# Six modulation rows of an adaLN transformer block: four of them moved from VectorE in the projections to TensorE in attention

## The chip, the cores and the metric

The kernel runs on the 8 cores of one Trainium2 chip; each core owns 256 of the 2048 tokens and computes keys and values of all tokens itself. No core waits for another. The metric is the device time of the slowest core, in microseconds (us).

## The reference, cut to what matters

```python
mod = (silu(c) @ wmod).reshape(1, 6, 1, -1)          # c: (1, 1024), wmod: (1024, 6 * 1024)
sa, ca, ga, sb, cb, gb = (mod[:, i] for i in range(6))
ga = (2 * (ga >= 0) - 1) * maximum(abs(ga), 0.25)
gb = (2 * (gb >= 0) - 1) * maximum(abs(gb), 0.25)
h = layernorm(x) * (1 + ca) + sa                     # x: (1, 2048, 1024)
q, k, v = h @ Wq, h @ Wk, h @ Wv                     # 32 query heads, 8 key heads, head size 32; rope on q and k
x = x + ga * (causal_attention(q, k, v) @ Wo)
h = layernorm(x) * (1 + cb) + sb
...                                                  # top-1 of 8 experts, rank 16
x = x + gb * expert_output(h)
```

Parts ca and sa of the modulation are needed before the first projection can be finished. Parts ga, gb, sb and cb are needed only for the output projection and behind it.

## The kernel before, in words

Each engine has its own program, written out by hand, and the engines meet at semaphores. No scheduler reorders anything: what stands behind a waiting instruction on its engine waits too. All matrix products of the kernel are in fp32 or in pairs of fp32r parts (a leading part "hi" and a rest "lo").

**Modulation.** `modulate(i)` multiplies one loaded tile of 128 rows of the transposed modulation matrix (512 KB, ring of 3, loaded by SyncE in `load_mod`) with the row silu(c) on VectorE and sums along the row; one call makes 128 of the 6144 values. There are 48 calls (`MODS`): 16 for ca and sa ahead of everything else, then 3 ahead of the first chunk, 6 per chunk of 512 tokens, the rest between the pieces of the query projection, and 3 in the steps 8, 9 and 10 of attention (`MOD_STEPS`).

**Projections.** There are four chunks of 512 tokens. For each TensorE runs `keys(n)` (96 matmuls, `turn_stats(n)` in the middle of it), `finish_keys`, and four times `values` and `finish_values`. `turn_stats(n)` waits for `st_ready`, the last write of VectorE's `norms(n)` (L813), which needs the statistics of four tiles of x loaded as rows (`load_rows`, ring of 3). Then come `queries(0)` to `queries(3)`, with `query_bias_part` (L1208: matmuls of 32 weight columns in four column strips). ScalarE makes the hi parts, VectorE or GpSimd the lo parts.

**Attention.** It has 8 groups of 14 steps (112 steps; a step is 128 keys, or two or three narrow blocks). `scores(t)` goes to PSUM banks 0 to 3, ScalarE takes the exponential, `weigh_values` follows three steps later, and GpSimd adds probabilities. The row maxima of the next groups are computed ahead: `max_unit` (L1331) fills bank 4 or 5 in turn on TensorE, `take_max` (L873, L877) reads it on VectorE, and a unit may start only when the unit two before it has been read. `MAX_AFTER[t]` is the list of units in step t. Per group VectorE also multiplies one tile of Wo (128 x 1024) by the gate row (L1050, in step 9 of the group), ScalarE makes its hi part (L720) and GpSimd its lo part (L1200). In group 7 the output projection `project` (L1457) begins; behind attention come its rest, the second norm and the experts.

## Time and profile before

| what | value |
|---|---|
| median of 2 runs | 468.6 us (468.33 to 468.86) |
| profiled execution, its own time | 466.12 us |
| its span on the slowest core (core 0) | 464.0 us |
| spans of the other cores | 450.8 to 462.9 us |
| TensorE busy, share of the span | 377.5 us, 81% |
| VectorE busy | 326.4 us, 70% |
| ScalarE busy | 161.8 us, 35% |
| GpSimd busy | 207.0 us, 45% |

The span is the time from the first to the last instruction of core 0; 2.1 us of the execution lie around it. Busy shares are averages over stages that differ: the projections end and attention begins at 259.88 us, and attention ends at 433.7 us.

### The profile page before, as it was taken

The page shows a single profiled execution, that of the slowest core. Times are in us where ns is not written, and L with a number is a line of the kernel's source. Part 1 is how long each engine was busy: PE and PEld are TensorE (multiplying, and loading weights), DVE is VectorE, ACT ScalarE, POOL GpSimd, SP SyncE. Part 2 cuts the span into 40 slices and gives each one's busy share as a digit, 9 for nine tenths or more (in the row PEclk, how much of TensorE's full clock was granted, in tenths as well). Part 3 has the DMA queues.
Part 4 walks back from the last instruction along what each step waited for, and adds up shares of the span by engine and source line. Part 5 has one row for each costly group of instructions (what it writes and reads, how often), then busy time and mean ns, then how long its engine had stood idle before and what let it go on. Part 6 is the DMA issues. An engine that isn't in the chain of part 4 may idle for free.

```text
span 464.0 us, 8383 instructions; the slowest of 8 cores (450.8 to 464.0 us)
## 1 busy us (share of the span) xinstructions
PE 377.5 (81%) x3369; PEld 269.1 (58%) x3369; DVE 326.4 (70%) x549; ACT 161.8 (35%) x273; POOL 207.0 (45%) x141
## 2 busy tenths in 40 slices
PE   3019634999859968989589979999999999999996
PEld 3017602878728835868366646565655656577873
DVE  2768756998589776976575888778877877830275
ACT  2132302051133133061320444556455555554321
POOL 1415600355355341341110293959595857788200
PEclk9999857699959968988976998999999999999999
DMA  7898998699878939887693224450505041010202
GB/s 166 292 272 253 302 308 275 173 296 240 256 228 251 246 113 287 198 256 247 165 280 91 92 92 108 137 147 3 150 2 148 16 136 45 7 48 0 93 0 90
DMA packets 29798, 75.50 MB, mean 163 GB/s; under 512 B 3632, under 2 KB 13120, under 8 KB 28864
## 3 DMA queue, kind: packets, MB, share of 16 engines
q1 hardware_dynamic: 27024, 65.02, 45.9%
q0 software_dynamic: 2736, 9.96, 9.6%
q8 instruction: 26, 0.43, 0.4%
q14 instruction: 12, 0.10, 0.1%
HBM read 67.59 MB, written 7.35 MB: 162 GB/s over the span
## 4 chain that ended last, share of the span: by engine, by line
PE 34%; DVE 18%; DMA 11%; issue 3%; ACT 1%; SPq 1%; POOL 0%; DVEq 0%
PE psum_banks L1331 9%; PE psum_banks L1351 6%; PE psum_banks L1374 6%; PE psum_banks L1457 5%; DMA wmod_ring<-in_wmod_t 5%; DVE products L760 4%; DVE part_max L873 3%; DMA q_stack<-q_split 2%; DMA x_rows<-in_x_rows 2%; DVE wo_raw L1050 2%; PE psum_banks L1389 2%; PE psum_banks L1334 1%; DVE split_ring L765 1%; DVE rotated_lo L857 1%; PE psum_banks L1237 1%
## 5 line engine op out<-in xcount | busy, mean ns | idle before, releaser
L708 ACT ACTIVATE probs<-psum_banks 128x1024 f32<-128x1024 f32 (+6 forms) x112 | 76.2, 688 | 96.8 <-PE psum_banks L1355 89.3
L873 DVE TENSOR_REDUCE part_max<-psum_banks 128x1 f32<-128x512 f32 x128 | 85.1, 685 | 31.2 <-PE psum_banks L1334 20.3
L760 DVE CUSTOM_DVE_ANT_0 products<-wmod_ring,c_rows 128x1024 f32<-128x1024 f32 x48 | 85.1, 1772 | 29.0 <-DMA wmod_ring<-in_wmod_t 26.8
L1194 POOL TENSOR_TENSOR prob_sums<-prob_sums,probs 128x896 f32<-128x896 f32 (+4 forms) x40 | 81.0, 2024 | 6.0 <-ACT probs L708 0.4
L1331 PE MATMUL psum_banks<-k_stack,q_by_sub 96*128 96x512 f32 (+1 forms) x160 | 71.9, 474 | 12.1 <-DVE part_max L877 4.6
L1237 PE MATMUL psum_banks<-split_ring,w_kv 128*128 128x512 f32 x192 | 51.2, 426 | 24.6 <-DVE w_kv L765 24.3
L1145 POOL TENSOR_TENSOR rotated<-c_wide 128x256 f32<-128x256 f32 x12 | 13.6, 1134 | 117.4 <-DVE c_wide L852 86.8
L1128 POOL TENSOR_TENSOR split_ring<-raw_ring,split_ring 128x1024 fp32r<-128x1024 f32 x16 | 40.3, 2518 | 56.1 <-ACT split_ring L586 56.1
L1237 PEld LDWEIGHTS psum_banks<-split_ring,w_kv 128*128 128x128 f32 x192 | 39.1, 208 | 35.3 <-issue 25.4
L1351 PE MATMUL psum_banks<-q_stack,k_stack 97*128 97x512 f32 (+4 forms) x192 | 58.4, 374 | 0.5 <-ACT probs L708 0.5
L1237 PE MATMUL psum_banks<-w_kv,split_ring 128*128 128x256 f32 x384 | 52.8, 297 | 0.0
L1237 PEld LDWEIGHTS psum_banks<-w_kv,split_ring 128*128 128x128 f32 x384 | 49.8, 203 | 3.4 <-issue 2.2
L1331 PEld LDWEIGHTS psum_banks<-k_stack,q_by_sub 96*128 96x128 f32 x160 | 31.5, 201 | 26.2 <-DVE part_max L873 12.7
L1374 PE MATMUL psum_banks<-probs,v_all 128*32 128x256 f32 (+15 forms) x1024 | 41.8, 287 | 0.0
L1351 PEld LDWEIGHTS psum_banks<-q_stack,k_stack 97*128 97x128 f32 x192 | 34.2, 194 | 11.7 <-issue 6.5
L1237 PE MATMUL psum_banks<-x_own,split_ring 128*128 128x256 f32 x192 | 32.8, 329 | 2.1 <-DVE split_ring L765 2.1
L1237 PEld LDWEIGHTS psum_banks<-x_own,split_ring 128*128 128x128 f32 x192 | 30.2, 231 | 5.9 <-issue 2.8
L889 DVE RECIPROCAL o_rec<-psum_banks 128x64 f32<-128x64 f32 x32 | 16.5, 534 | 22.7 <-PE psum_banks L1394 22.7
L622 ACT ACTIVATE rotated_hi<-rotated 128x512 fp32r<-128x512 f32 x12 | 7.6, 630 | 70.2 <-POOL rotated L1146 70.2
L1374 PEld LDWEIGHTS psum_banks<-probs,v_all 128*32 128x32 f32 x1024 | 23.1, 110 | 12.7 <-issue 6.3
L1355 PE MATMUL psum_banks<-masks_bf 128*128 128x32 bf16 (+1 forms) x192 | 26.7, 191 | 0.0
L586 ACT ACTIVATE split_ring<-raw_ring 128x1024 fp32r<-128x1024 f32 x16 | 16.5, 1055 | 24.2 <-DMA raw_ring<-in_x_t 24.2
(144 smaller groups left out, 521.2 us busy)
## 6 DMA issues: line engine op xcount, KB each, us to landing
wmod_ring<-in_wmod_t SPq DMA_DIRECT2D x48, 512.0 KB, 7.6
raw_ring<-in_x_t POOLq DMA_DIRECT2D x16, 512.0 KB, 8.2
x_rows<-in_x_rows SPq DMA_DIRECT2D x16, 512.0 KB, 10.1
k_stack<-k_split SPq DMA_DIRECT2D x8, 512.0 KB, 5.3
wo_raw<-in_wo SPq DMA_DIRECT2D x8, 512.0 KB, 6.2
raw_ring<-in_wq SPq DMA_DIRECT2D x5, 512.0 KB, 5.4
v_all<-in_wkv SPq DMA_DIRECT2D x4, 512.0 KB, 12.9
trig<-in_trig SPq DMA_DIRECT2D x8, 256.0 KB, 10.0
```

Source lines behind the costliest of these rows:

```text
L586: nc.scalar.activation(split[:, q % SPLIT_RING, 0], raw[:, q % RAW_RING], ACT.Copy).then_inc(hi_done, 1)
L708: nc.scalar.activation(dst, src, ACT.Exp, scale=SCORE_SCALE).then_inc(prob_ready, 1)
L760: nc.vector.tensor_tensor_reduce(junk[:], wm[:, i % MOD_RING], c_bc[:], 1.0, 0.0, ALU.mult, ALU.add, accum_out=mod[:, m:m + 1]).then_inc(w ...
L873: ins = nc.vector.tensor_reduce(part_max[:, s, key:key + 1], bank, op=ALU.max, axis=AX.X)
L1128: nc.gpsimd.tensor_tensor(split[:, q % SPLIT_RING, 1], raw[:, q % RAW_RING], split[:, q % SPLIT_RING, 0].bitcast(F32), ALU.subtract).then_ ...
L1194: nc.gpsimd.tensor_tensor(acc[:, :, kb * OWNB:], first, tile(kb), ALU.add).then_inc(sum_added, 1)
L1237: last = nc.tensor.matmul(dst, lhs(l, kt), rhs(r, kt), start=first and i == 0, stop=False)
L1331: last = nc.tensor.matmul(bank[:, col:col + n], q_sub[g % 2][:, s], ks[v][0:STACK, key:key + n], start=True, stop=not diagonal)
L1351: nc.tensor.matmul(dst, ks[v][:, kb * P:(kb + 1) * P], qs[v][:, j:j + per_bank, OWN - w:], start=True, stop=False)
L1355: last = nc.tensor.matmul(dst, ident_b, mask, start=False, stop=True)
L1374: last = nc.tensor.matmul(psum[j * HD:(j + 1) * HD, bank, OWN - w:OWN], v_all[:, kb, g * HD:(g + 1) * HD], probs[:, t % NP, at + j * w:at ...
L1457: last = nc.tensor.matmul(psum[:, PROJ_BANK[t] + half], l[:, g, rows], r[:, g, cols], start=g == 0 and i == 0, stop=g == KVH - 1 and i == 2)
```

## The change

Parts ca and sa stay as they were. The other four parts are no longer made with `modulate`; they are loaded as 8 half rows ("late rows", 2 MB each, ring of 2) by ScalarE's DMA queue during attention. For each half row TensorE runs 8 matmuls with silu(c) padded with zeros to 32 columns as weights (a `ROW` unit), VectorE copies the 128x512 result (L919 of the new kernel), TensorE turns it into four columns of the modulation table by 4 matmuls against a column of ones (a `COLUMN` unit, two steps later), and VectorE copies these. `ROW` and `COLUMN` units stand in the list of maxima units and use their two banks. The gate values are computed in step 33, the gate row is turned in step 34. The 8 tiles of Wo are multiplied by the gate row two per group in groups 3 to 6 instead of one per group, from a ring of 2.

```diff
-MOD_ORDER = [part * KT + kt for part in (CA, SA, GA, GB, SB, CB) for kt in range(KT)]
-MOD_GATES = 4 * KT
-
-MOD_STEPS = [8, 9, 10]
-MOD_LATE = len(MOD_STEPS)
-MOD_FIRST = 2 * KT
-MOD_PER_CHUNK = 6
+MOD_ORDER = [part * KT + kt for part in (CA, SA) for kt in range(KT)]
+MOD_FIRST = len(MOD_ORDER)
 MOD_RING = 3
+
+LATE_PARTS = [GA, GB, SB, CB]
+LATE_ROWS = 2 * len(LATE_PARTS)
+LATE_SLOTS = 2
+ROW_AT = [16, 20, 26, 30, 36, 42, 48, 54]
+COLUMN_LAG = 2
+GATES_AT, GATE_ROW_AT = 33, 34
+FFN_SCALE_AT = ROW_AT[-1] + COLUMN_LAG + 1
+LATE_LOAD_AT = {6: [0, 1], **{ROW_AT[j] + 2: [j + LATE_SLOTS] for j in range(LATE_ROWS - LATE_SLOTS)}}
...
-GATE_AT, GATE_FIRST = 9, 12
-WO_AT, WO_FIRST = 11, 13
+WO_RING = 2
+WO_GATE_AT = {45: 0, 51: 1, 59: 2, 65: 3, 73: 4, 79: 5, 87: 6, 93: 7}
+WO_HI_AT = {t + 2: i for t, i in WO_GATE_AT.items()}
...
+            t = len(out)
+            at = (len(todo) + 1) // 2
+            if t in ROW_AT:
+                todo.insert(at, (ROW, ROW_AT.index(t)))
+            if t - COLUMN_LAG in ROW_AT:
+                todo.insert(at, (COLUMN, ROW_AT.index(t - COLUMN_LAG)))
+            if t == GATE_ROW_AT:
+                todo.insert(at, (GATE_ROW, 0))
...
+            def load_late(j):
+
+                if j >= LATE_SLOTS:
+                    late_row_made(act, j - LATE_SLOTS)
+                act.dma_start(wm_late[:, j % LATE_SLOTS], io["wmod_late"][j]).then_inc(late_loaded[j % LATE_SLOTS], 16)
...
+                if t in LATE_LOAD_AT:
+                    if t == 6:
                         projections_over(act)
-                    act.wait_ge(wo_gated, g + 1)
-                    nc.scalar.activation(wo_hi[:, g], wo_raw[:], ACT.Copy).then_inc(wo_hi_ready, 1)
+                    for j in LATE_LOAD_AT[t]:
+                        load_late(j)
...
+                if g == ROW:
+                    nc.vector.tensor_copy(late_row[:, m % 2], bank).then_inc(rows_copied, 1)
+                    return
+                if g == COLUMN:
+                    column = LATE_PARTS[m // 2] * KT + m % 2 * (KT // 2)
+                    nc.vector.tensor_copy(mod[:, column:column + KT // 2], bank[:, 0:KT // 2]).then_inc(columns_copied, 1)
+                    return
...
+                if g == ROW:
+                    pe.wait_ge(c_pad_ready, 1)
+                    pe.wait_ge(late_loaded[m % LATE_SLOTS], 16 * (m // LATE_SLOTS + 1))
+                    for kk in range(KT):
+                        col = kk % 4 * HD
+                        last = nc.tensor.matmul(bank[col:col + HD], c_pad[:, kk], wm_late[:, m % LATE_SLOTS, kk], start=kk < 4, stop=kk >= KT - 4)
+                    last.then_inc(max_ready, 1)
+                    return
+                if g == COLUMN:
+                    pe.wait_ge(rows_copied, m + 1)
+                    for i in range(KT // 2):
+                        last = nc.tensor.matmul(bank[:, i:i + 1], late_row[:, m % 2, i * P:(i + 1) * P], ones[:, 0:1], start=True, stop=True)
+                    last.then_inc(max_ready, 1)
+                    return
```

SyncE's queue, behind the loads for chunk 1 and up to the loads of Wq. Before (L431 loads a modulation tile, L435 a tile of x rows, L450 stores rotated keys, L440 loads rope tables):

```order
L435 DMA x_rows<-in_x_rows 128x1024 x3
L450 DMA k_split<-rotated_hi 128x2x256
L450 DMA k_split<-rotated_lo 128x2x256
L431 DMA wmod_ring<-in_wmod_t 128x1024
L435 DMA x_rows<-in_x_rows 128x1024
L450 DMA k_split<-rotated_hi 128x2x256
L450 DMA k_split<-rotated_lo 128x2x256
L431 DMA wmod_ring<-in_wmod_t 128x1024 x5
L440 DMA trig<-in_trig 128x2x256 x2
L435 DMA x_rows<-in_x_rows 128x1024
```

The same stretch of the changed kernel (L474 x rows, L489 stores, L479 rope tables):

```order
L474 DMA x_rows<-in_x_rows 128x1024 x3
L489 DMA k_split<-rotated_hi 128x2x256
L489 DMA k_split<-rotated_lo 128x2x256
L474 DMA x_rows<-in_x_rows 128x1024
L489 DMA k_split<-rotated_hi 128x2x256
L489 DMA k_split<-rotated_lo 128x2x256
L479 DMA trig<-in_trig 128x2x256 x2
L474 DMA x_rows<-in_x_rows 128x1024
```

The modulation loads, 6 per chunk, are gone from between the other loads and stores.

TensorE's steps 16 to 17 (group 1) before: L1331 is a maxima unit, L1374 and L1389 weigh values and sums.

```order
L1331 MATMUL psum_banks<-k_stack,q_by_sub 128x512
L1374 MATMUL psum_banks<-probs,v_all 32x64 x4
L1374 MATMUL psum_banks<-probs,v_all 32x48 x4
L1374 MATMUL psum_banks<-probs,v_all 32x32 x4
L1389 MATMUL psum_banks<-probs,ones_sum 32x64 x4
```

The same place of the changed kernel, where bias_weights is the name of the tile that now holds the padded silu(c):

```order
L1415 MATMUL psum_banks<-k_stack,q_by_sub 128x512
L1393 MATMUL psum_banks<-wmod_late,bias_weights 32x512 x8
L1458 MATMUL psum_banks<-probs,v_all 32x64 x4
L1458 MATMUL psum_banks<-probs,v_all 32x48 x4
L1458 MATMUL psum_banks<-probs,v_all 32x32 x4
L1473 MATMUL psum_banks<-probs,ones_sum 32x64 x4
```

The first of eight `ROW` units stands in the middle of TensorE's stream, behind a maxima unit and ahead of the values that ScalarE's probabilities already allow.

ScalarE's steps 4 to 7 of attention in the changed kernel (L755 exponentials, L678 the copy of the queries for the maxima of group 2); before, the two loads are not there:

```order
L755 ACTIVATE probs<-psum_banks 128x768
L755 ACTIVATE probs<-psum_banks 128x704
L755 ACTIVATE probs<-psum_banks 128x640
L678 ACTIVATE q_by_sub<-q_stack 96x1024
L684 DMA wmod_late<-in_wmod_late 128x4096 x2
L755 ACTIVATE probs<-psum_banks 128x576
```

ScalarE issues the first two late loads in step 6, behind a wait for the end of all projections, and the exponential of step 7 stands behind them.

## Rows read from the trace of the kernel before

**Rows 1.** Spans and granted TensorE clock of two cores

```profile
core 0: 464.0 us, clock 0.919
core 6: 450.8 us, clock 0.930
```

**Rows 2.** TensorE by stage, core 0: busy (instructions), clock, DMA share, GB/s

```profile
106.34:144.55 38.21, 31.11 (x167) 0.87 0.85 251
144.55:184.36 39.81, 34.15 (x180) 0.87 0.73 219
199.47:222.31 22.84, 19.78 (x119) 0.85 0.78 244
...
236.93:259.88 22.95, 19.97 (x87) 0.78 0.48 118
```

**Rows 3.** Attention, all engines by stretch: PE, PEld, DVE, ACT, POOL busy

```profile
259.88:283.64 23.76, 19.68 (x182) 12.50 (x182) 20.80 (x33) 10.94 (x17) 15.06 (x9) 0.93 0.25 89
...
305.90:327.40 21.50, 20.36 (x286) 12.90 (x286) 16.53 (x27) 11.74 (x18) 15.48 (x10) 1.00 0.31 82
259.88:433.68 173.80, 162.63 (x2276) 105.05 (x2275) 120.66 (x189) 90.86 (x134) 125.50 (x73) 0.99 0.27 75
```

**Rows 4.** TensorE in order of time around the waits inside two chunks

```profile
120.48 5.73 PE L1237 MATMUL psum_banks<-split_ring,w_kv 128*128 128x512 f32 x24
133.31 0.79 PE L1230 MATMUL psum_banks<-identity,rstd_wide 128*128 128x128 f32 x2 [7.10 <-DVE rstd_wide L813]
...
138.29 6.33 PE L1237 MATMUL psum_banks<-split_ring,w_kv 128*128 128x512 f32 x24
...
168.66 0.80 PE L1230 MATMUL psum_banks<-identity,rstd_wide 128*128 128x128 f32 x2 [4.24 <-DVE rstd_wide L813]
```

**Rows 5.** What VectorE waited for ahead of the first wait in rows 4

```profile
129.05 0.69 DVE L789 BATCH_NORM_STATS2 ln_stats<-x_rows 128x6 f32<-128x512 f32 x1 [6.28 <-DMA x_rows<-in_x_rows]
```

**Rows 6.** What SyncE's queue waited for: total, times, longest

```profile
SPq L431 <- DVE modulation L760: 91.5, 31, 11.8
```

**Rows 7.** TensorE in order of time, query projection

```profile
204.19 2.97 PE L1237 MATMUL psum_banks<-x_own,split_ring 128*128 128x256 f32 x12 [2.08 <-DVE split_ring L765]
...
231.48 0.60 PE L1331 MATMUL psum_banks<-k_stack,q_by_sub 96*128 96x512 f32 x1 [3.31 <-ACT q_by_sub L637]
```

**Rows 8.** TensorE: matmuls of 32 weight columns, in order of time

```profile
212.54 1.06 PE L1208 MATMUL psum_banks<-raw_ring,bias_weights 128*32 128x512 f32 x8
...
292.21 1.04 PE L1374 MATMUL psum_banks<-probs,v_all 128*32 128x256 f32 x16
```

**Rows 9.** TensorE: narrow matmuls in order of time, and a wait behind Wo

```profile
322.90 0.28 PE L1351 MATMUL psum_banks<-q_stack,k_stack 97*128 97x64 f32 x1
323.01 0.21 PE L1355 MATMUL psum_banks<-masks_bf 128*128 128x64 bf16 x1
...
323.56 0.49 PE L1331 MATMUL psum_banks<-k_stack,q_by_sub 96*128 96x512 f32 x1 [0.34 <-DVE part_max L877]
```

**Rows 10.** TensorE: loads of 128 weight columns (count, busy, mean ns)

```profile
L1505 PEld LDWEIGHTS psum_banks<-down,h_turned 128*128 128x128 f32 x32 | 4.5, 188 | 0.8 <-ACT h_turned L731 0.3
```

**Rows 11.** VectorE: a maxima unit read (busy, mean ns)

```profile
L873 DVE TENSOR_REDUCE part_max<-psum_banks 128x1 f32<-128x512 f32 x128 | 85.1, 685 | 31.2 <-PE psum_banks L1334 20.3 <-PE psum_banks L1331 8.8
```

**Rows 12.** VectorE: a tile of Wo times the gate row (ns min/median/max)

```profile
L1050 DVE TENSOR_TENSOR wo_raw<-wo_raw,gate_rows_bc x8: 1207/2053/2757, 282.2 to 416.8; 128x1024 f32<-128x1024 f32 x8
```

**Rows 13.** TensorE in order of time, first group

```profile
279.14 0.54 PE L1331 MATMUL psum_banks<-k_stack,q_by_sub 96*128 96x512 f32 x1 [2.87 <-DVE part_max L877]
```

**Rows 14.** DMA issues of 258 to 300 us: KB each, us to landing

```profile
wo_raw<-in_wo SPq DMA_DIRECT2D x2, 512.0 KB, 6.3
...
q_split<-rotated_lo SPq DMA_DIRECT2D x1, 256.0 KB, 2.1
```

**Rows 15.** DMA: all that core 0 moved from 0 to 82 us

```profile
DMA packets 7453, 21.95 MB, mean 268 GB/s; under 512 B 992, under 2 KB 1760, under 8 KB 7451
```

More of the change, by code:

```diff
@@ L150, in wait @@
         self.eng.wait_ge(self.sem, self.n)
+ROW, COLUMN, GATE_ROW = "row", "column", "gate row"
 def score_banks():
@@ L1456, in project @@
                     for i, (l, r) in enumerate(((o_hi, wo_hi), (o_hi, wo_lo), (o_lo, wo_hi))):
[L1457 removed]
+                        last = nc.tensor.matmul(psum[:, PROJ_BANK[t] + half], l[:, g, rows], r(g)[:, cols], start=g == 0 and i == 0,
                                                 stop=g == KVH - 1 and i == 2)
@@ L1582 @@
     x = a["L0_attn_x"].reshape(T, D)
+    parts = a["L0_wmod"].reshape(P, KT, 6, 2, CH)
+    wmod_late = np.stack([parts[:, :, part, half] for part in LATE_PARTS for half in range(2)])
     shared = {
```

189 lines of the change are left out of this document (108 added, 81 removed).

## The prediction, made before the changed kernel ran

> **What bounds the kernel now.** I read the spans of the cores first, then TensorE stage by stage, then what ended each of its waits, and last the durations of what the change adds. All cores do the same amount of work, yet core 6 needs 13.2 us less than core 0 [rows 1]: part of the slowest core's time is waiting that a luckier core does not have. In the table of stages the reader is to see two kernels in one. Until 259.88 us TensorE is often idle (31.11 of 38.21 us busy in the first stretch shown), its clock is below full (0.78 to 0.87) and the DMA engines are busy 0.73 to 0.85 of most of that time [rows 2]. In attention TensorE is busy 162.63 of 173.80 us at clock 0.99, and DMA is busy 0.27 [rows 3]. So the projections are held by loads and by VectorE, attention by TensorE itself. The change takes work from where TensorE waits and gives TensorE work where it does not.
>
> Where do the waits come from? TensorE stands in the middle of `keys(2)` for 7.10 us and of `keys(3)` for 4.24 us, both times for the last write of `norms` [rows 4]. VectorE is late there because a tile of x rows was not in: 6.28 us [rows 5]. Those loads stand in SyncE's queue behind the modulation loads, and that queue waited 91.5 us in all, 31 times, for VectorE to finish a `modulate` so that a slot came free [rows 6]. So one cause has two arms: the modulation's bytes, and its place in two in-order queues.
>
> **The gain in the projections.** 29 `modulate` calls leave VectorE before attention (3 more in it), and all 32 of their loads of 512 KB leave SyncE's queue there.
> First, the two waits. With the modulation gone, VectorE's work between `finish_keys(1)` and `norms(2)` is two rope products, four tiles of statistics and the norm, some 11 us; TensorE has 13.5 us of `values` and half of `keys` (5.73 us [rows 4]) to do in that time, 19 us. Even a load of x rows that takes 6 us longer is covered. I take both waits as gone: 7.10 + 4.24 = 11.3 us.
> Second, the clock. After the wait a pair of small matmuls takes 0.79 us and the eight pairs last from 133.31 to 138.29; the next 24 matmuls take 6.33 us against 5.73 at full clock [rows 4]. The granted clock there is the lower level, 1.2 GHz, and before the wait 2.4. Without the wait the eight pairs take some 3.1 us, so each wait costs another 1.9 + 0.6 = 2.5 us: 5 us for two.
> Third, the query stage. TensorE waits 2.08 us for a VectorE split that stands behind a `modulate`, and 3.31 us for queries that are stored and loaded again while modulation loads run beside them [rows 7]. 5.4 us go. The clock of 0.85 and 0.78 over 22.84 and 22.95 us [rows 2] says that 30% and 44% of them, 17 us, ran at half speed; some of this was idle, I take 10 us of work that halves: 5 us.
> Sum 11.3 + 5 + 5.4 + 5 = 26.7; I take 26, as TensorE reaches other suppliers earlier. Bounds: 13 (only half of the waits go, since x rows have their own ring of 3), and 32 (all the slow clock, and the small waits of the first chunk too). Ahead of the first chunk nothing changes: the 16 first calls stay.
>
> **The cost in attention.** All of this is TensorE's own time unless named.
> ROW units: 8 matmuls of 512 columns with 32 weight columns in four strips. Four such take 1.06 us, and eight of 256 columns 1.04 [rows 8]. Eight of 512 are twice the latter less one drain: 1.9 us, eight units 15.2 us. Bounds 8.5 (all eight in the time of four) and 17.
> COLUMN units: four matmuls of one column, each in two passes, so eight weight loads of 128 columns. A load with a narrow matmul behind it is followed by the next after 0.11 us (322.90 to 323.01) [rows 9]; eight are 0.9 us, eight units 7 us. Upper bound: nothing overlaps, eight times 188 ns [rows 10] = 1.5 us a unit, 12 us. Lower bound half of mine, 3.5. The gate row's transpose is 0.3 us.
> The Trainium skill ("TensorE: Matmul & The Clock Gate", LDWEIGHTS) says that a load takes its columns over 1.2 GHz, 107 ns for 128, whatever the rows. By that figure a unit is 0.85 us and the eight are 6.8 us, which would leave the sum as it is; the row's 188 ns is the span of one load, and the spacing of 0.11 us agrees with the page.
> VectorE copies each row (0.69 us, like a maximum [rows 11]) and each column (0.2). In groups 1 to 3 that is under 3 us more per group, while the Wo product of 2.05 us [rows 12] leaves groups 0 to 2; VectorE has 16.53 of 21.50 us busy [rows 3], and the groups get longer. No cost.
> First group: TensorE waits 2.87 us for maxima whose reads stand behind the three `modulate` calls of steps 8 to 10 [rows 13]. They go, with the slow clock behind them (0.93 of 23.76 us [rows 3]): minus 4.1 us.
> ScalarE: the wait for all projections moves from step 13 to step 6, ahead of the exponential of step 7. What it waits for is a store of 256 KB, which landed 2.1 us after issue [rows 14], about when ScalarE gets there; two issues follow. TensorE uses a step's probabilities three steps later. 0.5 us, from 0 to 2.
> Late loads: ScalarE issues two of 2 MB some 12 us into attention; SyncE adds two tiles of Wo and the expert weights, 2 MB more. The first ROW unit comes at about 25 us. At the 268 GB/s that the loads had in the first 82 us [rows 15], 2 MB are 7.8 us and all 6 MB 23. Shared, the first half row lands at about 25 to 28 us, the second at 35, before its use at 36. Later ones have eight steps, over 13 us. I take 1 us; bounds 0 and 8.
> The Trainium skill ("DMA: Bandwidth & Descriptors", Arbitration) says that a DMA engine takes packets from its queues in turn. By that the first half row gets half of the rate as soon as SyncE's four loads are in, and the wait is up to 3 us instead of 1; no row of this case shows two large loads on two queues with nothing else beside them.
> Wo: two products per group in groups 3 to 6. One now costs TensorE 0.34 us [rows 9]. The second stands in step 3 of a group, where VectorE has under 1 us of slack before the next maximum is due: 1 us each, four times, less what groups 1 and 2 save. 3 us, from 0 to 6. SyncE's order changes too (maxima rows behind the end of projections, gate row in group 2), with five steps or more to spare each time; the tail keeps its work.
> Sum: 15.2 + 7 + 0.3 - 4.1 + 0.5 + 1 + 3 = 22.9 us. Bounds 8 and 42.
>
> **The forecast.** 22.9 - 26 = -3.1 us. The profiled execution took 466.1 us, so 463.0 by its own time; the median of the runs is 2.5 us above it, so 465.5, say 465 us. A measurement of this kernel can tell 2% (9.4 us) from no change: the change gains and loses about the same.
>
> **Rivals.**
> *Late loads hold TensorE (slower).* A load of 512 KB in attention needed 6.3 us to land [rows 14]; if 2 MB on all eight cores at once scale with that, one takes 25 us. Two slots then give a half row per 12.5 us, a little more than the six steps between two ROW units (9.2 us plus 2.8 of added work). The first unit waits 12 us more and the others 0.5 each: 465 + 12 + 4 = 481 us. It decides from the point at which the first 2 MB take more than 13 us. For it: ROW units stand in order in TensorE's stream, and everything waits with them. Against it: the early rate, four times what a single small load shows.
> *The projections stay bound (slower).* The waits for `norms` are those of a ring of three x tiles, whose fourth tile of a chunk can be issued only when the first is read, and only half of the gain comes: 465 + 13 = 478 us. Then the bytes would have left, and not the wait. Against it: SyncE's 91.5 us, and the 19 us of cover.
> *The relief reaches further (faster).* Gain 32 instead of 26, ROW units near 1.5 us because strips overlap (3 us less), and rows that fill some of the 11 us in which TensorE is idle in attention (2 us): 465 - 6 - 3 - 2 = 454 us. For it: clock and idle time of all of the first 260 us hang on the same loads, and the slowest core counts, which has the most to gain. Against it: most of attention's idle time stands behind the turning of maxima, where no new unit is put.
>
> **How the numbers follow.** Forecast 0.53 (457 to 473), late loads 0.13, projections still bound 0.12, relief further 0.22. Faster than 459.2: all of the last and a little of the first, 0.25; slower than 478: most of the first two rivals, 0.19; in between 0.56. The range 453 to 480 holds the forecast, most of the third rival and half of the first two.
>
> **What the profile after would show.** Attention should start near 233 us on core 0 and last some 197 us. In the projections no wait for `rstd_wide` above 1 us, and clock above 0.95 from chunk 1 on. A ROW unit spaced 1.9 us, a COLUMN unit 0.9. No wait of TensorE on a late load above 3 us. Two Wo products per group with about 1 us of TensorE waiting behind the first of the two. The forecast is wrong if attention starts after 245 us, or if the late loads appear among TensorE's waits with more than 8 us, or if a group with two ROW units is longer than 29 us.

## The result, and the profile of the changed kernel

The changed kernel takes 484.2 us against 468.6 (medians of all runs), and it is 1.042 times the kernel before, 95% interval 1.033 to 1.051. The forecast was 465 us, and its range ended at 480, so it was wrong, and on the slow side. (This ratio and all others are of undisturbed runs alone; of e1_gate below only one run in four, at 482.4 us, was undisturbed, so it has no ratio, and its table row is read from a disturbed one.)

I read the changed kernel in the order of the forecast: spans, stages, added units, then waits. The profiled execution took 482.4 us. Spans of three cores, as in [rows 1]:

```profile
core 2: 480.6 us, clock 0.906
core 3: 463.1 us, clock 0.913
core 7: 480.6 us, clock 0.915
```

Core 2 is the one shown below; core 3 does the same work 17.5 us faster. TensorE by stage on core 2, with the stretches of [rows 2] first, and then attention (columns: stretch, length, busy with instructions, granted clock, DMA share, GB/s):

```profile
106.34:144.55 38.21, 38.21 (x240) 1.00 0.70 207
144.55:184.36 39.81, 39.39 (x240) 1.00 0.46 138
...
199.47:222.31 22.84, 18.74 (x90) 0.83 0.65 167
232.50:250.50 18.00, 16.29 (x150) 1.00 0.34 113
250.50:274.50 24.00, 19.34 (x225) 0.79 0.97 289
274.50:296.50 22.00, 21.70 (x308) 1.00 0.78 254
296.50:320.50 24.00, 19.78 (x201) 0.86 0.64 221
...
384.50:412.50 28.00, 25.11 (x244) 0.57 0.13 39
```

The projections did what was forecast in the chunks: both stretches run at full clock and almost without idle time, no wait for `rstd_wide` is left but one of 4.0 us ahead of the first chunk, and attention starts at 232.5 us on core 2, where the slowest core before started it at 259.9 [rows 3]. Compared slowest core with slowest core, the gain was there, and attention lost it and 16 us more. In the last rows above three stretches stand out by their clock: 0.79, 0.86 and 0.57. The reader should also see that in the last of them TensorE is busy for 25.11 of 28.00 us: what is lost there is mostly speed, not time.

The units that the change adds cost what was forecast. A ROW unit and a COLUMN unit in order of time at full clock (against [rows 8, 9]):

```profile
285.30 1.90 PE L1393 MATMUL psum_banks<-wmod_late,bias_weights 128*32 128x512 f32 x16
289.31 1.05 PE L1399 MATMUL psum_banks<-ones_sum,late_rows 128*128 128x1 f32 x8
```

And TensorE waits in three new places. In order of time on core 2 (in brackets the idle time before the instruction, and what ended it):

```profile
256.24 1.22 PE L1435 MATMUL psum_banks<-q_stack,k_stack 97*128 97x512 f32 x2 [3.90 <-DMA q_stack<-neg_max]
...
308.16 0.37 PE L1404 MATMUL psum_banks<-identity,gate_c 128*16 128x128 f32 x1 [3.46 <-DVE gate_c L975]
...
387.39 0.27 PE L1408 MATMUL psum_banks<-identity,q_max 128*8 128x128 f32 x1 [2.96 <-DVE q_max L946]
```

**Splitting attention into three sums.** From the first to the last product with the values I cut the time of every core into slices of 2 us. Idle is the length less TensorE's busy time; clock loss is the sum of busy time times (1 - clock); work is what remains, TensorE's time at full clock. Medians over the eight cores of one profiled execution, with the extremes for the clock loss; all later tables are made this way:

| kernel | start | length | work | idle | clock loss |
|---|---|---|---|---|---|
| before | 258 | 166.9 | 154.6 | 10.4 | 1.7 (1.6 to 3.4) |
| after | 237 | 209.5 | 174.1 | 18.6 | 15.2 (8.9 to 20.9) |

So attention grew by 42.6 us: 19.5 of work, 8.2 of idle time and 13.5 of clock. The forecast had 22.5 for the units, and for idle time and clock together less than 1. The median start came 21.7 us earlier.

The split between work and clock is not exact. All eight cores of the changed kernel do the same work, yet by this sum it falls from 175.0 and 175.3 us where the clock loss is 8.9 and 10.0 to 172.9 where it is 20.9. So some 0.2 us of each us booked as clock loss belongs to work: an estimate from these cores, by which the growth is about 22 us of work and 11 of clock.

**Where each wait comes from.** The first is the first turned maxima of group 1: four stores of 1 KB, issued from 245.08 to 247.24 us, the first 1.2 us behind two late loads of 2 MB on ScalarE's queue. TensorE stood for them from 252.34 to 256.24. The DMA issues between 244 and 256 us (KB each, median us to landing):

```profile
wmod_late<-in_wmod_late ACTq DMA_DIRECT2D x2, 2048.0 KB, 13.9
wo_raw<-in_wo SPq DMA_DIRECT2D x2, 512.0 KB, 14.5
down<-in_down SPq DMA_DIRECT2D x1, 544.0 KB, 16.7
```

Beside them a tile of Wo needs 14.5 us, where it needed 6.3 before [rows 14]. The second wait is the gate chain on VectorE, eight operations on 128x16 numbers and smaller. The third stands behind a Wo product that took 2.75 us. Here is VectorE at both places, and a Wo product in group 4 that took 1.22:

```profile
304.05 0.17 DVE L967 TENSOR_SCALAR gate_b<-gate_a 128x16 f32<-128x16 f32 x1
304.13 1.79 DVE L968 TENSOR_SCALAR gate_d<-gate_a 128x16 f32<-128x16 f32 x1
...
306.16 1.56 DVE L972 TENSOR_SCALAR gate_a<-gate_c 128x16 f32<-128x16 f32 x1
...
359.73 1.22 DVE L1094 TENSOR_TENSOR wo_raw<-wo_raw,gate_rows_bc 128x1024 f32<-128x1024 f32 x1
...
382.66 2.75 DVE L1094 TENSOR_TENSOR wo_raw<-wo_raw,gate_rows_bc 128x1024 f32<-128x1024 f32 x1 [0.55 <-DMA wo_raw<-in_wo]
```

GpSimd adds probabilities in both groups:

```profile
359.91 11.42 POOL L1250 TENSOR_TENSOR prob_sums<-prob_sums,probs 128x896 f32<-128x896 f32 x5
...
382.22 10.48 POOL L1250 TENSOR_TENSOR prob_sums<-prob_sums,probs 128x896 f32<-128x896 f32 x5
```

At 359.73 the product starts 0.18 us ahead of GpSimd's addition, takes 1.22 us, and the five additions take 11.42 us instead of 10.48. At 382.66 it starts 0.44 us behind one, held up by its own load, and takes 2.75. On core 0 a start 0.02 us behind was enough for 3.17 us. The same holds for an operation on 16 columns: 1.79 and 1.56 us instead of 0.17. These two end at 305.92 and 307.72 us, and GpSimd's additions under way end at 305.88 and 307.70; the operations that start in or beside the 0.14 us between two additions take 0.16 to 0.18. The Trainium skill ("SBUF — State Buffer", Who interferes with whom) says that VectorE and GpSimd share one pair of ports as an exclusive lock, for operations of VectorE with two inputs in SBUF or in a two-port mode: whoever starts first keeps it for the whole instruction. These rows agree. The chain thus takes 4.7 us (303.33 to 308.0), and 2.2 us where it stood before.

**And the clock.** TensorE on core 2, and then on core 6, where the longest wait in the same part of attention was 0.92 us:

```profile
384.00:390.00 6.00, 3.04 (x29) 0.87 0.00 0
390.00:402.00 12.00, 12.00 (x97) 0.50 0.14 45
402.00:414.00 12.00, 12.00 (x135) 0.57 0.15 45
```

```profile
384.00:390.00 6.00, 5.79 (x75) 1.00 0.01 1
390.00:402.00 12.00, 11.04 (x184) 1.00 0.29 91
402.00:414.00 12.00, 10.48 (x142) 1.00 0.01 2
```

Behind the wait of 2.96 us core 2 runs at 1.2 GHz from 388.5 to 412.5 us, always busy. From the `q_max` of step 3 in group 4 to that in group 6 it takes 55.6 us there and 44.6 on core 6: a wait that is 2.2 us longer goes with 11. Five cores had such a wait of 2.95 or 2.96 us in group 5: cores 2, 4 and 5 with a slow stretch of 23.9 us, cores 0 and 1 with one of 10.2. These are the five cores whose product began only when its tile had landed, and took 2.14 to 3.13 us; on the other three it took 1.22. In the kernel before, a wait of 2.9 us in the first group had 3.4 to 6.8 us at 1.2 GHz beside it.

A wait is not all of it. On core 0 the clock fell at 297.3 us, at the end of a `q_max` wait of 0.74 us and 2.0 us before TensorE began to stand for the gate row:

```profile
297.33 0.37 PE L1408 MATMUL psum_banks<-identity,q_max 128*8 128x128 f32 x1 [0.74 <-DVE q_max L946]
```

Waits of that length stand at full clock elsewhere, on core 6 for one. Why the clock fell there, the trace doesn't say.

### The profile page after: what moved, and what is told of

The parts are those of the page before. It is cut to its first block, busy times and chain, and to the rows that moved or that the text cites. A ratio compares the mean times of both kernels' runs of the same rounds, so it can differ in the third digit from the quotient of the medians.

```text
span 480.6 us, 8684 instructions; the slowest of 8 cores (463.1 to 480.6 us)
## 1 busy us (share of the span) xinstructions
PE 403.2 (84%) x3561; PEld 281.2 (59%) x3561; DVE 278.6 (58%) x501; ACT 162.7 (34%) x273; POOL 201.6 (42%) x143
## 4 chain that ended last, share of the span: by engine, by line
PE 61%; DMA 15%; DVE 14%; POOL 3%; issue 3%; ACT 3%; SPq 2%; DVEq 0%; POOLq 0%; ACTq 0%
PE psum_banks L1296 18%; PE psum_banks L1415 8%; DMA wmod_ring<-in_wmod_t 8%; PE psum_banks L1435 6%; PE psum_banks L1458 6%; PE psum_banks L1538 5%; PE psum_banks L1393 3%; DVE part_max L937 3%; DVE products L814 3%; POOL prob_sums L1250 2%; PE psum_banks L1473 2%; DMA q_stack<-neg_max 2%; DVE wo_raw L1094 2%; PE psum_banks L1399 2%; PE psum_banks L1289 2%
## 5 line engine op out<-in xcount | busy, mean ns | idle before, releaser
L755 ACT ACTIVATE probs<-psum_banks 128x1024 f32<-128x1024 f32 (+6 forms) x112 | 76.1, 688 | 140.3 <-PE psum_banks L1439 135.9
L1415 PE MATMUL psum_banks<-k_stack,q_by_sub 96*128 96x512 f32 (+1 forms) x160 | 77.6, 509 | 7.7 <-DVE part_max L937 2.9
L1250 POOL TENSOR_TENSOR prob_sums<-prob_sums,probs 128x896 f32<-128x896 f32 (+4 forms) x40 | 78.4, 1960 | 5.7
L1296 PE MATMUL psum_banks<-split_ring,w_kv 128*128 128x512 f32 x192 | 48.4, 410 | 24.2 <-DVE w_kv L819 24.2
L1435 PE MATMUL psum_banks<-q_stack,k_stack 97*128 97x512 f32 (+4 forms) x192 | 63.2, 401 | 5.0 <-DMA q_stack<-neg_max 3.9
L1189 POOL TENSOR_TENSOR rotated<-c_wide 128x256 f32<-128x256 f32 x12 | 9.4, 783 | 101.6 <-DVE c_wide L906 80.1
L1435 PEld LDWEIGHTS psum_banks<-q_stack,k_stack 97*128 97x128 f32 x192 | 37.1, 211 | 18.4 <-issue 8.4
L1415 PEld LDWEIGHTS psum_banks<-k_stack,q_by_sub 96*128 96x128 f32 x160 | 33.9, 216 | 21.8 <-DVE part_max L937 10.0
L1458 PE MATMUL psum_banks<-probs,v_all 128*32 128x256 f32 (+15 forms) x1024 | 44.4, 301 | 0.0
L814 DVE CUSTOM_DVE_ANT_0 products<-wmod_ring,c_rows 128x1024 f32<-128x1024 f32 x16 | 28.1, 1758 | 19.7 <-DMA wmod_ring<-in_wmod_t 14.0
L1458 PEld LDWEIGHTS psum_banks<-probs,v_all 128*32 128x32 f32 x1024 | 24.8, 116 | 14.6 <-issue 8.3
L953 DVE RECIPROCAL o_rec<-psum_banks 128x64 f32<-128x64 f32 x32 | 16.5, 535 | 26.4 <-PE psum_banks L1478 26.4
L1296 PE MATMUL psum_banks<-x_own,split_ring 128*128 128x256 f32 x192 | 29.2, 304 | 0.0
L1296 PEld LDWEIGHTS psum_banks<-x_own,split_ring 128*128 128x128 f32 x192 | 26.7, 207 | 3.6 <-issue 2.8
```

The costliest lines, as they stand in the source:

```text
L755: nc.scalar.activation(dst, src, ACT.Exp, scale=SCORE_SCALE).then_inc(prob_ready, 1)
L814: nc.vector.tensor_tensor_reduce(junk[:], wm[:, i % MOD_RING], c_bc[:], 1.0, 0.0, ALU.mult, ALU.add, accum_out=mod[:, m:m + 1]).then_inc(w ...
L953: link(nc.vector.reciprocal(o_rec[:, cols], psum[:, 6 + g % 2, OWN + cols.start:OWN + cols.stop]))
L1250: nc.gpsimd.tensor_tensor(acc[:, :, kb * OWNB:], first, tile(kb), ALU.add).then_inc(sum_added, 1)
L1296: last = nc.tensor.matmul(dst, lhs(l, kt), rhs(r, kt), start=first and i == 0, stop=False)
L1415: last = nc.tensor.matmul(bank[:, col:col + n], q_sub[g % 2][:, s], ks[v][0:STACK, key:key + n], start=True, stop=not diagonal)
```

## Experiments

Each ratio is to the kernel before, run beside it; its medians lay between 467.0 and 471.9 us, so kernels of different batches are compared by ratio, not by time.

**First batch: is it these three waits, each repaired by itself?** Each edit is to the changed kernel.

```
e1_gate:  -GATES_AT, GATE_ROW_AT = 33, 34
          +GATES_AT, GATE_ROW_AT = 33, 37
e2_wo:    -WO_GATE_AT = {45: 0, 51: 1, 59: 2, 65: 3, 73: 4, ...
          +WO_GATE_AT = {48: 0, 51: 1, 62: 2, 65: 3, 76: 4, ...
e3_loads: -LATE_LOAD_AT = {6: [0, 1], ...
          +LATE_LOAD_AT = {8: [0], 11: [1], ...
           (Wo 0 and 1, down, up: loaded in group 1 of SyncE's loop)
```

> The changed kernel with the gate row's transpose three steps later (step 37 instead of 34), nothing else. Theory of the three waits: the 3.5 us wait for gate_c goes, and with it some 5.4 us at 1.2 GHz behind it, which cost 2.7: 484 - 6.2 = 478 us, about 1.028 times the kernel before. Rival 1 (the clock falls for the added work as such, whatever the waits are): only 3.5 us go, 481. Rival 2 (TensorE is full and the wait only moves to the next unit of maxima): no gain, 484.

> The changed kernel with the first Wo product of groups 3 to 6 in step 6 of its group instead of step 3, behind the last maximum and q_max. Theory of the three waits: no wait for q_max above 1 us on any core, no clock below 0.95 between 340 us and the end of attention. Cores that lost 11 us in groups 5 and 6 (core 2) come down by 9 to 11 us; the slowest core then is one that never had this wait (core 7 with 480.6 us in the profiled execution), so the time falls by 1 to 8 us, 476 to 483. Rival 1 (clock falls for the added work): waits of 2.2 us go, clock stays low in these groups, 482. Rival 2 (the product blocks TensorE wherever it stands): the wait appears one or two steps later, 484.

> The changed kernel with the first late load issued in step 8 and the second in step 11 (before: both in step 6), and the first two tiles of Wo and the expert weights loaded in group 1, so that nothing large is under way when the four small stores of the first turned maxima go out. Theory of the three waits: the wait of 3.6 to 5.3 us at step 14 goes with 8 to 9 us at 1.2 GHz behind it (4.3 lost): 484 - 8.2 = 476 us, 1.016 times the kernel before. Rival 1 (clock falls for the added work): minus 4, 480. Rival 2 (the first half row is now late instead): a wait at step 16 of 3 us or more, 482 to 486.

> The three edits together. Theory of the three waits: 484 - 6.2 - 8.2 - 11 on the cores that had all, about 458 to 462 us, 0.98 to 0.985 times the kernel before. Rival 1 (the clock falls for the added work): only the waits go, 3.5 + 3.9 + 2.2: 474 us, 1.012. Rival 2 (waits move on): 480 or more.

| kernel | time, ratio (95%) | work | idle | clock loss |
|---|---|---|---|---|
| e1_gate | no ratio | 175.5 | 20.0 | 11.0 |
| e2_wo | 484.8, 1.034 (1.028 to 1.041) | 174.0 | 16.7 | 13.3 (8.9 to 29.2) |
| e3_loads | 482.6, 1.029 (1.022 to 1.036) | 174.7 | 17.4 | 11.6 (7.4 to 21.4) |
| e4_all | 484.0, 1.030 (1.022 to 1.039) | 174.7 | 20.9 | 14.6 |

My theory missed badly: all three together were to give a ratio of 0.98 to 0.985 and gave 1.030, with an interval that overlaps that of the changed kernel. Two of the repairs moved a wait on, as rival 2 had it, and the third did not repair. In e3_loads the first late load is issued 0.4 to 0.6 us behind the first of the four stores and so before the last, and the first wait stays: 1.2 to 1.3 us on three cores, 2.4 to 4.3 on five. In e4_all it is 2.3 to 4.5 us on all eight. On core 1:

```profile
257.65 1.22 PE L1436 MATMUL psum_banks<-q_stack,k_stack 97*128 97x512 f32 x2 [4.25 <-DMA q_stack<-neg_max]
```

So this batch does not test what attention would be without the first wait. How the gate's wait moved on, core 2 of e4_all shows (e1_gate has the same two waits): TensorE no longer waits for the gate row, but for the turned maximum that stands behind the same chain on VectorE, and at step 42 for the turned maxima of the next group, which now stand behind the gate row in SyncE's queue:

```profile
304.57 0.50 PE L1416 MATMUL psum_banks<-k_stack,q_by_sub 96*128 96x512 f32 x1 [2.75 <-DVE neg_max L931]
...
319.05 0.82 PE L1436 MATMUL psum_banks<-q_stack,k_stack 97*128 97x512 f32 x2 [2.99 <-DMA q_stack<-neg_max]
```

And e2_wo showed that my picture of the clock was too simple. It has no wait for `q_max` above 0.75 us. Its product in step 9 leaves a wait of 1.1 to 1.9 us on every core, 1.17 on core 4 and 1.16 on core 2:

```profile
402.35 0.49 PE L1415 MATMUL psum_banks<-k_stack,q_by_sub 96*128 96x512 f32 x1 [1.17 <-DVE part_max L941]
```

```profile
384.98 0.49 PE L1415 MATMUL psum_banks<-k_stack,q_by_sub 96*128 96x512 f32 x1 [1.16 <-DVE part_max L941]
```

What follows, by stretches, on core 4 and then on core 2:

```profile
402.00:408.00 6.00, 5.65 (x48) 0.66 0.26 84
408.00:414.00 6.00, 6.00 (x66) 0.50 0.28 94
```

```profile
385.00:391.00 6.00, 5.96 (x103) 1.00 0.27 90
```

The same wait is followed by 13.7 us at 1.2 GHz on one core and by nothing on another. Core 2 ended with a span of 461.6 us, core 4 with 483.9. For the reader of these traces the clock loss is a lottery, in which a new wait is a ticket, and the slowest of eight cores counts.

**Second batch: is it the waits or the added work?** e5_fix makes room at the source. e6_product and e8_rows, and e9_columns of the next batch, add one part each to the kernel before, and nothing else.

```
e5_fix:     +ROW_AT = [18, 22, 27, 31, 36, ...   GATES_AT, GATE_ROW_AT = 37, 39
            +WO_GATE_AT = {48: 0, 54: 1, 62: 2, 68: 3, ...
            +LATE_LOAD_AT = {11: [0, 1], ...      act.wait_ge(neg_in, 2 * GRP * 16)
             (gate row stored behind maxima_row(3))
e6_product: +if t in (45, 59, 73, 87):
            +    nc.vector.tensor_tensor(spare[:], gates[:, 1], gates[:, 0], ALU.mult)
e8_rows:    +for kk in range(KT): nc.tensor.matmul(bank[kk % 4 * HD:...], ident[:, 0:HD],
            +                                      gates[:, 0, 0:CH], ...)   # at eight steps
e9_columns: +for i in range(KT // 2): nc.tensor.matmul(bank[:, i:i + 1],
            +            gates[:, 0, i * P:(i + 1) * P], ones[:, 0:1], ...)  # at eight steps
```

> The changed kernel with each new wait met at its source, not only moved. The late loads are issued in step 11, and only when the four stores of the turned maxima have landed; rows in steps 18, 22, 27, 31 instead of 16, 20, 26, 30. VectorE makes the gate values in step 37, when GpSimd adds nothing, and the gate row is turned in step 39 and stored behind the turned maxima of group 3. The Wo products stand in steps 6 and 12 of their groups; the first Wo tiles load in group 1, the expert weights in group 2. Theory (what attention lost beyond the added 20 us of work is idle time of TensorE and the lower clock behind it): idle in attention falls from 17 to 20 us to 11 to 13, the clock costs 3 to 6 us instead of 9 to 21, and the time is 462 to 468, 0.985 to 1.0 times the kernel before. Rival 1 (the added work itself lowers the clock): clock loss stays above 12 us, 475. Rival 2 (the waits move on again): idle stays at 17 or more, 482.

> The kernel before, with one more product of 128x1024 on VectorE (of the two gate rows, into a tile that nobody reads) in step 3 of groups 3 to 6, where the changed kernel has its second Wo product. TensorE's work, the loads and the modulation are those of before. Theory (waits lower the clock, and a product there makes them): it lasts 1.2 us where it starts ahead of GpSimd's addition and 2.7 to 3.2 where it starts behind; in the second case TensorE waits some 3 us for q_max, and loses 4 to 10 us to the lower clock behind it. Some core meets one to four of these: 468.6 + 5 to 15, that is 474 to 484, 1.01 to 1.03. Rival 1 (clock falls only under the added matmuls): at most 4 times 0.8 us, 469 to 472, with the clock in attention as before. Rival 2 (no effect): 468.6.

> The kernel before, with the TensorE work of eight ROW units alone: in steps 16, 21, 26, 30, 36, 42, 49 and 54 eight matmuls of 512 columns with 32 weight columns each, on tiles that are resident, into a bank that the next maximum overwrites. No added load, no added work on VectorE, no added unit in the ring of banks. Theory (work costs itself, waits cost the clock): 8 x 1.9 = 15.2 us more in attention, idle and clock loss there unchanged (10.4 and 1.6 to 3.4 us): 484 us, 1.032. Rival 1 (the added work lowers the clock): a clock loss of 10 us or more, 494 or more. Rival 2 (the strips overlap with neighbours or fill idle time): 476.

> The kernel before, with the TensorE work of eight COLUMN units alone: in steps 18, 22, 28, 32, 38, 44, 50 and 56 four matmuls of one column on resident tiles, into a bank that the next maximum overwrites. Nothing else is added. In the changed kernels many stretches at 1.2 GHz begin within 5 us behind such a unit, also where TensorE had waited only 0.1 us. Theory B (narrow matmuls lower the clock as a wait does): eight times 0.95 us, and 4 to 10 us more from the lower clock: 480 to 486, 1.025 to 1.037, clock loss in attention above 5 us on most cores. Rival (they cost only their own time, only waits lower the clock): 476, 1.016, clock loss as before (1.6 to 3.4).

| kernel | time, ratio (95%) | work | idle | clock loss |
|---|---|---|---|---|
| e5_fix | 480.9, 1.024 (1.015 to 1.032) | 174.8 | 16.5 | 15.2 |
| e6_product | 470.5, 0.999 (0.993 to 1.005) | 153.9 | 10.4 | 2.8 (1.6 to 6.8) |
| e8_rows | 482.9, 1.028 (1.020 to 1.036) | 170.1 | 9.5 | 1.7 (1.5 to 3.4) |
| e9_columns | 471.9, 1.011 (1.004 to 1.018) | 161.5 | 9.5 | 1.7 (1.5 to 3.4) |

These are the cleanest results of the study. Eight ROW units add 15.5 us of work and nothing else; eight COLUMN units add 6.9 us and nothing else. e8_rows on core 0:

```profile
300.00:350.00 50.00, 48.29 (x638) 1.00 0.26 70
350.00:400.00 50.00, 48.02 (x642) 1.00 0.27 71
```

So each kind of added matmul, alone in the kernel before, does not lower the clock, the narrow ones included: theory B of e9_columns fails there, and its rival was right. Both kinds together, as the changed kernel has them two steps apart, no run adds alone. Together the two make 22.4 us of work, about the 21.7 us by which attention starts earlier: by this sum the change would have come out near zero, as forecast, without new idle time and clock loss. That e6_product changed nothing says less than I wanted. Its operands are always there, so it started ahead of GpSimd's addition (by some 0.18 us on cores 0, 2 and 5) and took 1.21 or 1.22 us, four times of four on all eight cores; the wait for `q_max` stayed at 0.8. A second product in step 3 is harmless then. In group 5 of the changed kernel it was the landing of its own tile that made it late; the product of 3.17 us in group 4 of core 0 had not waited for its tile. e5_fix missed its 462 to 468: the waits for the first turned maxima and for the gate chain were gone, but TensorE stood for late loads (2.1 to 3.8 us on four cores) and for `q_by_sub` (2.2 to 4.7 on seven), and a product in step 12 made waits of 1.5 and 1.7 us. On core 3 and core 1:

```profile
264.28 3.64 PE L1395 MATMUL psum_banks<-wmod_late,bias_weights 128*32 128x512 f32 x16 [3.77 <-DMA wmod_late<-in_wmod_late]
```

```profile
270.99 0.77 PE L1417 MATMUL psum_banks<-k_stack,q_by_sub 96*128 96x512 f32 x1 [4.69 <-ACT q_by_sub L679]
```

**Third batch: slack and spreading.** e11_slack takes e5_fix, puts the products in steps 6 and 9, the late loads in steps 11 and 15, and one maximum from step 10 to 11 (`AFTER_MAX = {7: 1, 8: 1, 10: 1, 11: 2, ...`). e10_spread also moves each COLUMN unit to the end of its step's list and puts its last three matmuls between matmuls of the next step's scores.

> The same kernel without the spreading: each COLUMN unit's four matmuls follow one another. Theory B: clock loss of 7 to 12 us remains, nearly all of it in groups 1 to 4 behind COLUMN units, time 472 to 478, that is 6 to 9 us above the spread one. Rival (only waits count): 465 to 470, as the spread one.

> The changed kernel with the slack of the run beside it (late loads in steps 11 and 15 behind the turned maxima, gate values in step 37, Wo products in steps 6 and 9, one maximum moved from step 10 to 11), and the four matmuls of each COLUMN unit spread, one each between two matmuls of the next step's scores. Theory B: what a COLUMN unit does to the clock goes; clock loss in attention 2 to 5 us, idle 12 to 14, time 463 to 470, 0.985 to 1.0. Rival (only waits count): no better than the same kernel without the spreading.

e11_slack: 475.3 us, 1.017 (1.012 to 1.022), idle 14.5, clock loss 11.8. e10_spread: 1.014 (1.006 to 1.021), idle 14.5, clock loss 8.2 (5.1 to 16.1). The slack is worth 2.5% against the changed kernel. The two forecasts missed: theory B had the spread kernel 6 to 9 us ahead, the rival had both at 465 to 470 us. Spreading cannot be told from not spreading by these intervals; what it does stays open.

**Fourth batch: the bytes.** In e10_spread the queries of group 3 had landed 16.5 to 18.3 us after their issue on cores 1, 3 and 4. Two ways to order the bytes, one to take them away:

```
e13_pieces:  each late load as four of 512 KB in successive steps
             +act.dma_start(wm_late[:, j % LATE_SLOTS, 2 * q:2 * q + 2], ...)
e12_metered: e10_spread with the same, rows in steps 18, 23, 28, 33, ...
e15_oneload: +if j == 0:        # in load_late; every ROW unit reads slot 0
```

> The changed kernel with its late loads cut into four of 512 KB each, issued in successive steps (from step 6, step 10, and then two steps behind the row that frees the slot); nothing else is moved. Theory C: the wait for the turned maxima at step 14 (3.6 to 5.3 us on seven cores) falls below 1.5 us, with the 7 to 14 us at 1.2 GHz behind it; the waits for the gate values and for q_max stay. Time 484 minus 4 to 9, 475 to 480, 1.015 to 1.027. Rival (the stores land late whatever is beside them, or bytes count and not their order): 484, the wait stays above 3 us.

> The kernel with spread COLUMN units and slack, with rows in steps 18, 23, 28, 33, 38, 43, 48 and 53, and each late load of 2 MB cut into four of 512 KB, issued in four successive steps (from step 10, step 14, and two steps behind the row that frees the slot). In the spread kernel TensorE still waited 1.7 to 4.3 us for q_by_sub, whose q_stack had needed 18 us to land beside the late loads. Theory C (the late loads cost nothing at their own place, but hold the small transfers of the other queue): q_stack lands within 8 us, the waits for q_by_sub and for the turned maxima are below 0.5 us, idle in attention 10.5 to 12, clock loss 3 to 6, time 462 to 468, at or below the kernel before. Rival (bytes count, not their order): as the spread kernel, 470 to 475, or a wait for a late piece appears.

> The changed kernel with one late load instead of eight: all eight ROW units multiply the first half row of the weights (so the gates' second halves and the second norm's modulation are computed from the wrong weights). TensorE, VectorE and all else do the same work; 14.7 of the 16.8 MB moved beside attention are gone. Theory C (bytes delay small transfers, waits follow, the clock follows the waits): the wait for the turned maxima at step 14 falls from 3.6 to 5.3 us to 1 to 2.5, the waits for q_by_sub vanish, the gate and q_max waits stay (3.5 us, and 3.0 on some cores): 484 - 5 to 9 = 475 to 479 us, 1.015 to 1.025. Rival (the bytes are innocent, the wait is made by the four expert and Wo loads on the same queue): 484.

e13_pieces: 494.8 us, 1.049 (1.042 to 1.055), idle 20.5, clock loss 21.8. e12_metered: 486.6 us, 1.026 (1.019 to 1.032), idle 16.0, clock loss 10.8. Both missed. In pieces the wait for the first turned maxima did fall (0.67 us on core 2, 0.6 to 2.9 on the eight cores), but the queries came later still: on core 2 they landed 16.2 us after their issue instead of 9.9, and ScalarE, which copies them, stood for them. TensorE and then ScalarE:

```profile
276.88 0.77 PE L1419 MATMUL psum_banks<-k_stack,q_by_sub 96*128 96x512 f32 x1 [8.08 <-ACT q_by_sub L682]
```

```profile
275.72 1.06 ACT L682 ACTIVATE q_by_sub<-q_stack 96x1024 fp32r<-96x1024 f32 x1 [10.30 <-DMA q_stack<-q_split]
```

The DMA share was 0.97 in this stretch of the changed kernel, and in pieces it is 0.97 and more from 245 to 265 us; my reading is that reordering bytes there only chooses who is late. e15_oneload leaves out seven of the eight late loads, so seven of its eight late rows are computed from the wrong weights. It took 478.7 us, 1.023 (1.018 to 1.028), against 1.042, as expected: the wait for the first turned maxima is at most 1.2 us and absent on four cores, none for `q_by_sub` is left in attention, idle 13.9, clock loss 7.8. The late bytes cost about 2% of the time, though TensorE never waited on a late load in the changed kernel.

**Fifth batch: move less, and at a quiet time.** e14_half is the kernel before with only the second norm's 16 parts moved. e16_half_later moves its loads.

```
e14_half:       MOD_ORDER = [... for part in (CA, SA, GA, GB) ...]   MOD_PER_CHUNK = 3
                LATE_PARTS = [SB, CB]   ROW_AT = [30, 38, 44, 52]
                LATE_LOAD_AT = {15: [0], 20: [1], 32: [2], 40: [3]}
e16_half_later: ROW_AT = [33, 39, 46, 54]
                LATE_LOAD_AT = {24: [0], 31: [1], 38: [2], 45: [3]}
```

> The kernel before, with only the modulation of the second norm (16 of the 32 moved parts) taken to TensorE, in four rows in steps 30, 38, 44 and 52, loaded from step 15 on. Both gates stay in the projections on VectorE (three modulations per chunk instead of six), and the gate row, the Wo products and SyncE's order stay as before. Theory (the gain is real, the loss is what the gates' move and the crowded first group add): half or more of the gain, 13 to 22 us; cost 4 times 1.9 + 0.95 = 11.4 us, no wait above 1 us, clock loss in attention below 5: 457 to 467 us, 0.975 to 0.997 times the kernel before, and less than any kernel with all four parts moved. Rival 1 (the waits for x rows stay until all the modulation is gone): 475. Rival 2 (rows and loads in attention bring their waits wherever they stand): 470 to 478.

> The half-moved kernel with its four late loads in steps 24, 31, 38 and 45 (before: 15, 20, 32, 40) and the rows in steps 33, 39, 46 and 54, nothing else. Theory C (what hurts is a transfer that lands late beside the late loads): the wait of 5 to 11 us for the maxima behind the Wo product of group 1 goes, idle in attention falls from 13 to 18 us to 10 to 11, clock loss to 2 to 4, and the time by 6 to 9 us: 459 to 463 us, 0.983 to 0.99 times the kernel before, faster than both kernels. Rival (the half move gains and loses the same): 466 to 470.

e14_half: 469.0 us, 1.004 (1.000 to 1.008), work 164.2, idle 15.2, clock loss 4.1; between its forecast and its rivals. Attention started 12.6 us earlier, and then VectorE stood before a Wo product, and TensorE behind it for 5.2 to 11.0 us on every core. On core 6 the tile landed 24 us after its issue at 265.76, with late loads issued at 265.11 and 273.08:

```profile
289.64 1.23 DVE L1100 TENSOR_TENSOR wo_raw<-wo_raw,gate_rows_bc 128x1024 f32<-128x1024 f32 x1 [11.78 <-DMA wo_raw<-in_wo]
```

e16_half_later, the same work and the same bytes issued when no tile is awaited (on core 5 the first late load goes out at 278.84, and the tile issued at 266.61 had landed after 8.5 us): 458.3 us, 0.981 (0.977 to 0.984), faster than both kernels. Work 165.5, idle 7.0, clock loss 0.0 on six cores and 5.1 on two. Attention on core 5, its slowest:

```profile
249.00:300.00 51.00, 48.39 (x645) 1.00 0.62 193
300.00:350.00 50.00, 48.23 (x641) 1.00 0.49 154
350.00:400.00 50.00, 47.55 (x715) 1.00 0.16 47
```

Its largest wait for a maximum or `q_max` there is 0.8 us. From e14_half to e16_half_later attention is 10.0 us shorter; in the two profiled executions it also starts 5.2 us earlier, which the edit doesn't touch. The rows themselves moved by one to three steps too, and this was not tested apart. With that said, the pair and its traces show that late bytes as such are not the cost: their meeting a transfer that the next step needs is.

The same kernel shows that the clock can fall without a wait. On core 0 the only wait from 312 to 326 us is one of 0.19 us at 322.13; a ROW unit runs from 319.42 and a COLUMN unit from 323.41, and the clock falls at 324.2:

```profile
312.00:324.00 12.00, 11.81 (x135) 1.00 0.10 26
324.00:334.00 10.00, 10.00 (x128) 0.51 0.52 145
```

Neither e8_rows nor e9_columns has such a stretch behind its added units. Whether the two kinds one behind the other set it off is not tested.

## Why the prediction was wrong, point by point

**What bounds the kernel: right.** Both halves of the picture held, and removing the modulation's loads and calls freed the projections.

**Gain in the projections, 26 us: near in size, and in part by luck.** The slowest start of attention went from 265.9 (core 0) to 238.9 us (core 1), first product with the values: 27 us; the median start gained 21.7. One of its parts was wrong: the query stage still runs at 0.83 and TensorE still waits 2.7 us for `q_by_sub` in it, where I had 5.4 us of waits and 5 of clock gone. Another was too small: idle time and clock of the first two stretches of [rows 2] come to 21 us, of which I had priced 16.3, and on core 2 they were gone. And of SyncE's 91.5 us of waiting, 39.1 in 12 waits belong to the first 16 calls and are still there on core 0.

**ROW 15.2 and COLUMN 7 us: right.** 15.5 and 6.9 us when added alone (e8_rows, e9_columns), 19.5 of work for all in the changed kernel, or about 22 with the estimate above.

**First group, minus 4.1: wrong in sign.** The wait for maxima behind the modulations did go. In its place came 3.6 to 5.3 us for the turned maxima on seven cores, 3.9 on core 2, with 10 us at 1.2 GHz beside it. The step that failed is that of SyncE's order, "with five steps or more to spare each time": I counted steps, which on core 2 came to 7.3 us from the first issue to the point at which TensorE stood, and took for granted that four stores of 1 KB land quickly. Beside 4 MB of late loads and 2 MB of SyncE's TensorE could go on only 11.2 us after the first issue, over 8 us after the last.

**Late loads, 1 us: right for TensorE's own wait (none), wrong as a price.** I asked only when the late loads would be late. Taking seven of eight away (e15_oneload) gave back nearly 2%, or 9 us; as TensorE had not waited on a late load, it came through other transfers and the clock. The rival "late loads hold TensorE" had the right resource, a time close to the result (481) and the wrong victim.

**Gate row, 0.3 us: wrong.** I priced the transpose and not the chain ahead of it, which the change moved beside GpSimd's additions: 4.7 us instead of 2.2, and 3.5 us of TensorE waiting on most cores. The rule for a moved step, that every instruction it takes along counts, I did not apply here.

**Wo, 3 us: wrong where it mattered.** Where the product took 1.22 us the wait for `q_max` was 0.8, about my 1 us. Where it started behind GpSimd's addition, in group 5 of five cores and in group 4 of core 0, the wait was 2.95 or 2.96 us, and on core 2 it went with 11. [rows 12] had shown 1207, 2053 and 2757 ns for one and the same operation; I took the middle as its cost and did not ask what made three values of it.

**The clock was in no cost term.** I had priced two waits of the projections with their slow clock behind them, 2.5 us each, and credited that as a gain. A like or higher price came with most of the new waits in attention, and I had not charged any. It was the largest miss: 13.5 us (some 11 by the estimate above) of the 20 by which attention came out longer than its 22.9; the 42.6 us lie even above the upper bound of 42. On core 2 the three waits are 10.3 us, where one of 2.9 went, and the slow stretches beside them 41; that is nearly all of its idle time and clock loss above those before. But which wait becomes expensive on which core the traces do not tell beforehand, and stretches with no such wait exist. What makes the clock fall in these stays open.

## What to carry to other kernels

Work that is moved into a phase where the bottleneck engine is full costs its own time only if no wait comes with it: ask of every transfer in that phase, the smallest first, what it now lands beside, and of every small VectorE operation what GpSimd is doing then. Charge each new wait of TensorE with the slow clock that may come with it, and reckon with the core that draws the worst. When moving everything loses, try to move the part that nobody waits for, to a time when nobody waits for a load.

## What the hardware showed that I had not expected

- A wait of TensorE of 1.17 us was followed by 13.7 us at 1.2 GHz on one core, one of 1.16 by none on another; one of 2.96 us by 24 us at 1.2 GHz with TensorE busy all the time, on two other cores by 10.2. On one core of e16_half_later 10.2 us at 1.2 GHz began with no wait above 0.19 us in the 12 us before.
- An operation of VectorE on 128x16 numbers took 1.79 us instead of 0.17 beside GpSimd's additions, and one on 128x1024 took 1.22, 2.75 or 3.17 us by a start 0.18 us ahead or 0.44 or 0.02 us behind one.
- Four stores of 1 KB needed over 8 us to land, and a tile of 512 KB 24 us instead of 6.3, beside loads of 2 MB on another queue. With four loads of 512 KB in place of each, the stores came sooner (TensorE waited 0.67 us instead of 3.9 on core 2), and the queries later (16.2 us to landing instead of 9.9).
